# Float32r splits of the value and output weights made on chip, beside an attention loop of eight head pairs

## What was changed

Value and output weights are split on chip into a high and a low float32r part, in rings of buffers, and their projections become three float32r products; ScalarE makes the high parts (copies), GpSimd the low parts (subtractions). `x1` and the attention output are split on VectorE. The division of the probabilities moves from VectorE to ScalarE, the multiplications by the gates from VectorE to GpSimd. The gates are spread behind the first query/key projection and no longer behind the second. The layer norms' normalisation, transposes and first products go by halves. In lists below, "..." marks what is left out.

```diff
+V_RAW, V_RING, O_RAW, O_RING = 3, 2, 2, 3
-FIRST_BUSY, LN_BUSY = 6, (4, 3)
+FIRST_BUSY, LN_BUSY = 6, (3, 3)
...
-            dve.tensor_scalar(xn[:, :], src, moments[:, l, 0:1], rstd[:, l:l + 1], ...)
+            for k in range(KT):
+                half = slice(k * P, (k + 1) * P)
+                dve.tensor_scalar(xn[:, half], src[:, half], moments[:, l, 0:1], rstd[:, l:l + 1], ...)
...
@@ blk.gpsimd
+            def wv_low(g):
+                for k in range(KT):
+                    pool.wait_ge(s("wv_high"), 2 * g + k + 1)
+                    pool.tensor_tensor(wv_l[:, g % V_RING, k, :], wv[:, g % V_RAW, k, :], wv_h[:, g % V_RING, k, :].bitcast(F32), ALU.subtract)...
+            def gate_wo(g):
+                pool.wait_ge(s(f"ld_o{g}"), 16)
+                for i in range(2):
+                    two = slice(2 * i, 2 * i + 2)
+                    pool.tensor_tensor(wo[:, g % O_RAW, two, :], wo[:, g % O_RAW, two, :], gate_bc[:, 0, :]..., ALU.mult)...
+            def wo_low(g):
+                for i in range(2):
+                    pool.wait_ge(s("wo_high"), 2 * g + i + 1)
+                    pool.tensor_tensor(wo_l[:, g % O_RING, two, :], wo[:, g % O_RAW, two, :], wo_h[...].bitcast(F32), ALU.subtract)...
+            wv_low(0)
+            pool.wait_ge(s("gates"), ROWS)
+            gate_wo(0)
+            wv_low(1)
+            wo_low(0)
+            gate_wo(1)
+            wv_low(2)
+            wo_low(1)
+            pool.wait_ge(s("ld_w2"), 16)
+            for i in range(MB // 2):
+                gate_w2(i)
+            wv_low(3)
+            for g in range(2, GROUPS):
+                gate_wo(g)
+                wo_low(g)
             for i in range(SPLIT_MB // 2):
-                pool.wait_ge(s("w2_gated"), i + 1)
-                pool.tensor_scalar(w2_h[:, two, :], w2[:, two, :], 1.0, 0.0, ALU.mult, ALU.add)...
                 pool.wait_ge(s("w2_high"), i + 1)
                 pool.tensor_tensor(w2_l[:, two, :], w2[:, two, :], w2_h[:, two, :].bitcast(F32), ALU.subtract)...
@@ blk.tensor
             def project_v(g):
-                    mm = pe.matmul(bank_v[:, :], x1[:, k, :], wv[:, g, k, :], ...)
+                    mm = three(pe, bank_v[:, :], x1_h[:, k, :], x1_l[:, k, :], wv_h[:, g % V_RING, k, :], wv_l[:, g % V_RING, k, :], ...)
             def out_project(p):
-                pe.wait_ge(s("attention"), p + 1)
-                pe.wait_ge(s("weights_gated"), p + 1)
+                pe.wait_ge(s("attention_low"), p + 1)
+                pe.wait_ge(s("wo_split"), p + 1)
...
-                    mm = pe.matmul(bank_o[:, 0:DIM], at[:, p % AT, a, :], wo[...], ...)
+                    mm = three(pe, bank_o[:, 0:DIM], at_h[:, p % AT, a, :], at_l[:, p % AT, a, :], wo_h[...], wo_l[...], ...)
-            project_qk(0)
+            project_first_qk()
+            spread()
             project_qk(1)
-            spread()
+            scores(0)
             project_v(0)
-            scores(0)
             scores(1)
@@ blk.scalar
+            def softmax_scale(p):
+                act.wait_ge(s("inverse_sums1"), p + 1)
+                for a in range(2):
+                    last = act.activation(prob[:, p % 2, a, :], prob[:, p % 2, a, :], ACT.Copy, scale=inv1[:, p % 2, a:a + 1])
+            def wv_high(g, k):
+                act.activation(wv_h[:, g % V_RING, k, :], wv[:, g % V_RAW, k, :], ACT.Copy)...
+            def wo_high(i):
+                act.wait_ge(s("weights_gated"), i + 1)
+                act.activation(wo_h[:, g % O_RING, two, :], wo[:, g % O_RAW, two, :], ACT.Copy)...
...
             for p in range(PAIRS - 2):
                 probs_out(p)
                 if p in V_STEPS:
                     values_out(1 + V_STEPS.index(p))
                 if p == PAIRS - 3:
                     probs_out(PAIRS - 2)
                 softmax_exp(p + 2)
+                softmax_scale(p + 2)
+                if p in (0, 2):
+                    for k in range(KT):
+                        wv_high(p // 2 + 2, k)
+                if p == 0:
+                    wo_high(2)
+                if p == 1:
+                    wo_high(3)
+                if p == 3:
+                    wo_high(4)
+                    wo_high(5)
+                if p == 4:
+                    wo_high(6)
+                    wo_high(7)
             probs_out(PAIRS - 1)
+            for i in range(SPLIT_MB // 2):
+                w2_high(i)
@@ blk.vector
             def softmax_divide(p):
                 dve.reciprocal(inv1[:, p % 2, :], sum1[:, p % 2, :])...
-                dve.tensor_tensor(prob[:, p % 2, :, :], prob[:, p % 2, :, :], inv1[...], ALU.mult)...
             def attention_biased(p):
-                dve.tensor_tensor(at[:, p % AT, :, :], bank_a[p][...], qkv_b[...], ALU.add)...
+                dve.tensor_tensor(at_h[:, p % AT, :, :], bank_a[p][...], qkv_b[...], ALU.add)...
+                for a in range(2):
+                    last = dve.scalar_tensor_tensor(at_l[:, p % AT, a, :], bank_a[p][...], qkv_b[...], at_h[:, p % AT, a, :].bitcast(F32), ALU.add, ALU.subtract)
-            def gate_w2(i): ...
-            def gate_wo(i): ...
```

More of the change, by code:

```diff
@@ L139, in build_program @@
         wqk = sb("wqk", [P, PAIRS, KT, 4, DH])
-        wv = sb("wv", [P, GROUPS, KT, HPG * DH])
-        wo = sb("wo", [P, GROUPS, HPG, DIM])
+        wv = sb("wv", [P, V_RAW, KT, HPG * DH])
+        wv_h = sb("wv_h", [P, V_RING, KT, HPG * DH], F32R)
+        wv_l = sb("wv_l", [P, V_RING, KT, HPG * DH], F32R)
+        wo = sb("wo", [P, O_RAW, HPG, DIM])
+        wo_h = sb("wo_h", [P, O_RING, HPG, DIM], F32R)
+        wo_l = sb("wo_l", [P, O_RING, HPG, DIM], F32R)
+        x1_h = sb("x1_h", [P, KT, D], F32R)
+        x1_l = sb("x1_l", [P, KT, D], F32R)
         w2_h = sb("w2_h", [P, MB, DIM], F32R)
@@ L159, in build_program @@
         prob_t = sb("prob_t", [P, 2, 2 * D])
-        at = sb("at", [P, AT, 2, D])
+        at_h = sb("at_h", [P, AT, 2, D], F32R)
+        at_l = sb("at_l", [P, AT, 2, D], F32R)
         x_gate = sb("x_gate", [P, DIM])
@@ L206, in ln_normal, with ln_modulate_act, ln_modulate_dve @@
             dve.wait_ge(s(f"ln_rstd{l}"), 1)
-            dve.tensor_scalar(xn[:, :], src, moments[:, l, 0:1], rstd[:, l:l + 1],
-                              ALU.subtract, ALU.mult).then_inc(s(f"ln_normal{l}"), 1)
+            for k in range(KT):
+                half = slice(k * P, (k + 1) * P)
+                dve.tensor_scalar(xn[:, half], src[:, half], moments[:, l, 0:1], rstd[:, l:l + 1],
+                                  ALU.subtract, ALU.mult).then_inc(s(f"ln_normal{l}"), 1)
         def ln_turn(pe, l, bank):
-            pe.wait_ge(s(f"ln_normal{l}"), 1)
             for k in range(KT):
+                pe.wait_ge(s(f"ln_normal{l}"), k + 1)
                 pe.transpose(bank[k][:, 0:P], xn[:, k * P:(k + 1) * P], ident[:, :]).then_inc(s(f"ln_turned{l}"), 1)
-        def ln_modulate_act(act, l, bank, dst):
+        def ln_modulate_act(act, l, k, bank, dst):
             act.wait_ge(s("modulation"), l + 1)
[L217 to L221, removed]
+            act.wait_ge(s(f"ln_turned{l}"), k + 1)
+            act.activation(dst[:, k, :], bank[k][:, 0:P], ACT.Identity, bias=mod[:, 4 * l + k:4 * l + k + 1],
+                           scale=mod[:, 4 * l + 2 + k:4 * l + 3 + k]).then_inc(s(f"ln_modulated{l}_{k}"), 1)
+        def ln_modulate_dve(dve, l, k, bank, dst):
             dve.wait_ge(s("modulation"), l + 1)
-            dve.wait_ge(s(f"ln_turned{l}"), 2)
-            dve.tensor_scalar(dst[:, 1, :], bank[1][:, 0:P], mod[:, 4 * l + 3:4 * l + 4], mod[:, 4 * l + 1:4 * l + 2],
-                              ALU.mult, ALU.add).then_inc(s(f"ln_modulated{l}"), 1)
+            dve.wait_ge(s(f"ln_turned{l}"), k + 1)
+            dve.tensor_scalar(dst[:, k, :], bank[k][:, 0:P], mod[:, 4 * l + 2 + k:4 * l + 3 + k], mod[:, 4 * l + k:4 * l + k + 1],
+                              ALU.mult, ALU.add).then_inc(s(f"ln_modulated{l}_{k}"), 1)
         blk = ctx.enter_context(nc.Block())
@@ L239, in load_chunk @@
             def load_chunk(what, g):
-                dst = (wv if what == "v" else wo)[:, g, :, :].rearrange("p a n -> p (a n)")
+                ring = V_RAW if what == "v" else O_RAW
+                if g >= ring:
+                    sp.wait_ge(s("wv_split" if what == "v" else "wo_split"), 2 * (g - ring + 1))
+                dst = (wv[:, g % V_RAW, :, :] if what == "v" else wo[:, g % O_RAW, :, :]).rearrange("p a n -> p (a n)")
                 sp.dma_start(dst, (w_v if what == "v" else w_out)[g]).then_inc(s(f"ld_{what}{g}"), 16)
@@ L306, in _ @@
                                qkv_b[:, 0:2 * NH1].rearrange("p (w h) -> p w h", w=2), HALF_SCALE1, None, ALU.mult)                .then_inc(s("qk_bias"), 1)
-            pool.wait_ge(s("ln_modulated0"), KT)
+            pool.wait_ge(s("ln_modulated0_1"), 1)
             pool.wait_ge(s("rows_read"), 2)
```

(144 more changed lines are left out.)

1 line of the change is left out of this document (removed).

## The program it belongs to

```python
ada = (timestep_embed @ ada_w + ada_b)[:, None, :]
shift1, scale1, gate1, shift2, scale2, gate2 = jnp.split(ada, 6, axis=-1)
x1 = _ln(x) * (1.0 + scale1) + shift1
qkv = (x1 @ qkv_w + qkv_b).reshape(Bc, Tc, 3, H, DH)      # 128 rows, H = 16, DH = 128
q, k, v = (qkv[:, :, 0], qkv[:, :, 1], qkv[:, :, 2])
attn = jnp.einsum('bthd,bshd->bhts', q, k) * DH ** (-0.5)
attn = jax.nn.softmax(attn, axis=-1)
attn_out = jnp.einsum('bhts,bshd->bthd', attn, v).reshape(Bc, Tc, INNER)   # INNER = 2048
x = x + gate1 * (attn_out @ out_w + out_b)                # out_w is 2048 x 256
x2 = _ln(x) * (1.0 + scale2) + shift2
h = jax.nn.gelu(x2 @ ffn_w1 + ffn_b1, approximate=False)  # 256 -> 1024
x = x + gate2 * (h @ ffn_w2 + ffn_b2)
```

## The kernel as it stood

| | before |
|---|---|
| time, median of 3 runs | 77.96 us |
| time of the profiled execution | 78.22 us |
| its span on the slowest core | 76.4 us |
| PE busy / share / instructions | 71.8 us / 94% / 666 |
| DVE | 40.4 us / 53% / 98 |
| ACT | 31.2 us / 41% / 88 |
| POOL | 10.3 us / 14% / 25 |
| DMA | 13.11 MB, mean 172 GB/s |

### Profiler output for the unedited kernel

One profiled execution on the slowest core, in us unless ns is written; L12 is line 12 of the kernel. 1 busy time (PEld: TensorE's weight loads), 2 busy tenths in 40 slices (PEclk: granted clock), 3 DMA queues, 4 the chain that ended last, 5 costly groups with the idle time before them and its releaser, 6 DMA issues.

```text
span 76.4 us, 1695 instructions; the slowest of 8 cores (74.9 to 76.4 us)
## 1 busy us (share of the span) xinstructions
PE 71.8 (94%) x666; PEld 60.9 (80%) x666; DVE 40.4 (53%) x98; ACT 31.2 (41%) x88; POOL 10.3 (14%) x25
## 2 busy tenths in 40 slices
PE   6999999999999999999999999999999997999950
PEld 6889787887878994977989796899869885799920
DVE  0022799224654145681695959668917726447220
ACT  6109003779125604753424242350536453855400
POOL 5560000000001000000009072530000000030000
PEclk9999999999999999999999999999999999999999
DMA  0649989999999964843957889997000000000002
GB/s 10 216 99 322 320 266 287 294 320 307 330 317 343 362 232 58 304 189 103 253 197 204 197 225 240 279 257 253 4 0 0 0 0 9 0 0 0 0 0 69
DMA packets 3751, 13.11 MB, mean 172 GB/s; under 512 B 416, under 2 KB 800, under 8 KB 3488
## 3 DMA queue, kind: packets, MB, share of 16 engines
q1 hardware_dynamic: 3744, 13.02, 56.9%
HBM read 12.88 MB, written 0.13 MB: 170 GB/s over the span
## 4 chain that ended last, share of the span: by engine, by line
PE 77%; DVE 10%; DMA 4%; ACT 3%; issue 2%; DVEq 0%
PE bank L494 17%; PE bank L504 9%; PE bank L544 8%; PE bank L514 6%; PE bank L589 5%; PE bank L420 5%; PE bank L535 4%; DVE max_cols L720 4%; DMA head<-front_dram 4%; PE bank L373 3%; PE bank L336 3%; PE bank L330 2%; PE bank L523 2%; PE bank L446 2%; PE bank L352 2%
## 5 line engine op out<-in xcount | busy, mean ns | idle before, releaser
L494 PE MATMUL bank<-x,wqk 128*128 128x128 f32 x128 | 15.5, 276 | 0.1
L494 PEld LDWEIGHTS bank<-x,wqk 128*128 128x128 f32 x128 | 14.8, 192 | 0.3 <-DVE x L224 0.3
L330 PE MATMUL bank<-const-float32-1.0 128*128 128x128 f32 x64 | 10.8, 312 | 0.8 <-PEq L912 0.8
L330 PEld LDWEIGHTS bank<-const-float32-1.0 128*128 128x128 f32 x64 | 9.6, 222 | 1.6 <-issue 1.1
L667 ACT ACTIVATE prob<-bank,nmax 128x128 f32<-128x128 f32 x16 | 5.7, 366 | 8.2 <-DVE nmax L775 8.2
L544 PE MATMUL bank<-wo,at 128*128 128x256 f32 x32 | 8.1, 380 | 0.0
L504 PE MATMUL bank<-wv,x 128*128 128x512 f32 x16 | 7.6, 599 | 0.0
L768 DVE SCALAR_TENSOR_TENSOR qk<-bank,qk_b 128x512 f32<-128x512 f32 x8 | 5.5, 685 | 3.5 <-PE bank L494 3.5
L775 DVE TENSOR_REDUCE nmax<-bank 128x2 f32<-128x256 f32 x8 | 3.4, 424 | 6.4 <-PE bank L514 6.4
L625 ACT ACTIVATE exp<-bank 128x512 f32<-128x512 f32 x8 | 4.1, 604 | 6.0 <-PE bank L373 6.0
L535 PEld LDWEIGHTS bank<-prob_t,v_sb 128*128 128x128 f32 x32 | 4.8, 191 | 1.7 <-issue 1.4
(11 more groups left out here) (101 smaller groups left out, 103.6 us busy)
## 6 DMA issues: line engine op xcount, KB each, us to landing
wqk<-w_qk_dram SPq DMA_DIRECT2D x8, 512.0 KB, 7.5
wv<-w_v_dram SPq DMA_DIRECT2D x4, 512.0 KB, 11.4
wo<-w_out_dram SPq DMA_DIRECT2D x4, 512.0 KB, 8.9
exp<-w_dram SPq DMA_DIRECT2D x2, 1024.0 KB, 6.0
ada<-ada_w_dram SPq DMA_DIRECT2D x3, 512.0 KB, 7.2
head<-front_dram SPq DMA_DIRECT2D x1, 257.5 KB, 3.0
w_o<-wo_t_dram SPq DMA_DIRECT2D x1, 256.0 KB, 4.5
tab<-table_dram SPq DMA_DIRECT2D x1, 163.0 KB, 2.9
```

The costliest lines, as they stand in the source:

```text
L330: pe.matmul(bank[:, 0:P], ones, ones, start=True, stop=True)
L494: mm = pe.matmul(bank_qk[p % 2][:, w * D:(w + 1) * D], wqk[:, p, k, w, :], x1[:, k, :], start=(k == 0), stop=(k == KT - 1))
```

## Timing with the edit

The edit cost 8.1% of the run time.

The kernel became slower: 84.34 us (median of 4, 83.82 to 84.93) against 78.15 us in the same comparison, a ratio of 1.081 with a 95% interval of 1.077 to 1.085. Medians here are of all runs and ratios of the fast ones alone, because in some runs the cores of one die are slower, so a ratio can differ a little from the quotient of two medians. The profiled execution's span went from 76.4 to 81.8 us.

What follows compares the result with a forecast made beforehand. TensorE alone would end near 75 us, but GpSimd was expected to become the slower engine: attention ends 2.1 us later, the MLP's earlier start returns about 0.5 us, so 77.96 + 1.7, about 79.7 us (75.7 to 82.0).

Steps and rivals of the forecast that it cites:

- the one that was priced: Loop's end: ScalarE's copy of the last gated output weights delays pair 5's evacuation to near 58.6 us from 53.6.
- TensorE's saving: Value and output projections: three float32r products replace each float32 matmul, saving 1.1 us on each kind of projection.
- The forecast took the chain of waits before: Changed stage before the change: bound by TensorE, its matmuls back to back, only about 0.1 us idle.
- GpSimd's list (last gating at 58 us): GpSimd through the last output-weight gating: 26 operations from 24.95 us, 33.0 us in all, ending about 58 us.
- The 1.27 us an operation: GpSimd's list: time of a 128x512 subtraction, used for all 26 operations, gatings included.
- Which gating blocks: End of GpSimd's list: the last output weights, gated at about 58 us, hold up pair 5; attention ends 2.1 us later.
- a chain of 6.5 us to the end: After pair 5's evacuation starts: last pair's scores through output projection take about 6.5 us; attention ends near 65.5 us.
- Half-wise starts (0.5 us twice): Each layer's first product starts on its first half, saving perhaps 0.5 us twice.
- The forecast's way to the other side: GpSimd gating at 1.0 us or less, list done by 53 us, TensorE sets the end: about 75.5 us.

## Review

### Why the prediction was wrong

The forecast was 79.7 us (75.7 to 82.0) against 77.96; measured were 84.34 us. The direction and the engine were right, the size was not: +1.7 us forecast, +6.2 us measured. The direction came from another wait than the one that was priced, so it is in part luck.

The main cause of the outcome: GpSimd was given more work than the attention lasts (31 operations of 128x512, about 39 us, for a loop over the head pairs that took 31.8 us before), and ScalarE, which executes in order, was made to copy that work's results, and other weights, ahead of the evacuations that TensorE waits for: the copies of the turned probabilities out of PSUM. With the multiplications by the gates back on VectorE alone the kernel took 81.52 us; with ScalarE's copies moved behind the evacuations as well, 78.13 us, the time of before. Below, a step is the stretch from one pair's query/key projection to the next, and step s uses pair s's turned probabilities.

- **TensorE's saving (2.2 us forecast): right in the row, lost in the sum.** A value projection fell from 1.72 to 1.38 us (six products of 0.23), an output projection from 0.86 to 0.71 us: 4 x 0.34 + 8 x 0.15 = 2.6 us. Yet in the kernel at 78.13 us nothing is gained in all. There, steps 1 to 4 took 15.81 us instead of 16.76, and the stretch from step 5 to the last output projection 11.45 instead of 10.36. In that stretch TensorE now waits three times: 0.71 us behind VectorE's gating of output weights, which took 1.63 us beside GpSimd, 0.2 us for ScalarE's scaling and 0.45 us for VectorE's low part of the attention. In the two kernels with GpSimd's list reordered and the gates left on it (81.92 and 82.43 us) the stretch took 10.88 and 10.93 us, so about 0.6 us belongs to the gates on VectorE; the rest was not tried separately. The forecast took the chain of waits before to run through TensorE's matmuls back to back; from 40.3 to 43.8 us it ran through VectorE and ScalarE, with TensorE idle 0.15 us, but steps 1 to 4 gained all the same.
- **GpSimd's list (last gating at 58 us): near.** It ended at 59.7 us. The 1.27 us an operation held for gating too; starts are 1.24 us apart. The list also waited 3.0 us, mostly for ScalarE's copies, which the forecast put at nothing; an earlier start and the shorter spacing made up for half of that.
- **Which gating blocks: the step that failed.** The output weights come in four groups, 0 to 3. The forecast followed the list to its end and let the last group hold up pair 5. ScalarE met the list one step sooner: group 2's gating ended at 54.8 us and held up pair 4, which was evacuated at 55.3 us instead of 51.1. A whole step of TensorE's work still lay behind it, 13.5 us to the end of the last output projection, where the forecast counted a chain of 6.5 us to the end. The last group's gating, at 59.7 us, then held up nothing: its copies began at 59.97 us, when the scaling ahead of them was done, and TensorE did not wait for pair 5. Step 4 cost 4.02 us more than before, and a reordering of GpSimd's list by itself, groups 2 and 3 ahead of the gating of `ffn_w2`, took 3.25 us of that away (81.92 us in all).
- **The clock was left out.** TensorE idled 3.26 us in step 4 and was then granted 0.50, 1.2 GHz. With idle matmuls in that gap the clock stayed at 1.0 and the kernel took 83.51 us: the clock's part is about a microsecond, 0.8 us by the medians and 0.9 us in step 4.
- **ScalarE's copies were priced where they wait, not where they stand.** The forecast took them to cost only while they waited for GpSimd. One to three copies of about 0.55 us stood ahead of the evacuation in each of steps 1 to 4, though ScalarE idled 1.1 to 1.7 us behind it: with the gates back on VectorE, those four steps took 19.09 us, and with the copies moved 15.81 us. This 3.3 us is a missing term as large as the blocked gating. It is the place and not the amount: ScalarE is busy 45.8 us in the changed kernel's profile and 45.6 us in that of the kernel at 78.13 us.
- **Half-wise starts (0.5 us twice): nearly nothing.** From the end of layer 0's projection to the first query/key product it is 2.94 us before and 2.90 after; from the end of the last output projection to the end of the kernel 10.79 and 10.71. In the second the chain now runs through the modulation rows and VectorE's list, so the first half's early start gains little.

Two other causes can be put aside by the changed kernel's own rows. Weight loads did not hold the engines up: no wait of GpSimd, ScalarE or TensorE in the loop ends with one. Nor did GpSimd slow VectorE there: its longest operation in the loop, the addition to the queries and keys, took 0.69 us before and after.

The forecast's way to the other side, GpSimd at 1.0 us an operation and 75.5 us, did not happen. The kernel with the gates back on VectorE and the copies moved, in which GpSimd waits up to 4.8 us at a time, still takes 78.13 us, which suggests that a faster GpSimd alone would not have reached 75.5; it was not shown.

### What to carry to other kernels

Lay an in-order engine's list beside the times at which its inputs come, entry by entry: here the first entry that waited set the loss, not the last, and all that stood behind it waited too. Put filler work (splits, copies for later) right behind the operation that another engine waits for, where the engine idles, and not ahead of it. Add up the new owner's whole list against the length of the stage before moving work to it. Reordering an overfull list moves the loss into the next stage: with GpSimd's and ScalarE's lists both reordered, and the gates left on GpSimd, the loop fell to 31.1 us, but the stretch behind it grew from 10.7 to 15.7 us and the kernel took 82.43 us.

### What the runs showed of the hardware

- GpSimd takes 1.24 us from start to start for a float32 operation on two 128x512 operands, gating or subtraction; VectorE took 0.68 us for the same gating. The Trainium skill ("GPSIMD Engine Reference", "3.1 Elementwise — side-by-side cycle accounting") gives about 2.6 cycles an element for two inputs; at its 1.2 GHz that is an estimate of 1.11 us, and the trace is about a tenth slower.
- VectorE and GpSimd slow each other on operands in SBUF. VectorE's two 128x128 normalisations took 0.60 us alone and 1.56 to 1.97 us beside GpSimd's subtractions; its multiplication of a pair's probabilities 0.42 and up to 1.43 us; its gating 0.67 and up to 1.63 us; and GpSimd's subtractions for the value weights went from a mean of 1.30 to 1.48 us once VectorE gated beside them. The Trainium skill ("SBUF — State Buffer", "Who interferes with whom") puts such contention down to the one port pair that the two share, an exclusive lock; the numbers agree in kind. VectorE's reading of PSUM was not slowed: the attention's high part took 0.42 us in every kernel.
